# The first path and the end of the p correction regrouped in a FitzHugh-Nagumo sweep on eight cores

**Profiler page.** One profiled execution on the slowest core, in us unless ns is written; L12 is line 12 of the kernel. 1 busy time (PEld: TensorE's weight loads), 2 busy tenths in 40 slices (PEclk: granted clock), 3 DMA queues, 4 the chain that ended last, 5 costly groups with the idle time before them and its releaser, 6 DMA issues.

```text
span 99.6 us, 1678 instructions; the slowest of 8 cores (97.7 to 99.6 us)
## 1 busy us (share of the span) xinstructions
PE 62.9 (63%) x583; PEld 49.2 (49%) x583; DVE 65.0 (65%) x174; ACT 41.0 (41%) x107; POOL 11.4 (11%) x46
## 2 busy tenths in 40 slices
PE   5941000486889899800699998667699998022750
PEld 5930000266758787500699875434266787012320
DVE  0553179955255551779930668999679999999260
ACT  3940173032423706843950397589734000352000
POOL 7678960000000000000000000000000000000000
PEclk9998555555699999999556999999999999555555
DMA  1799820000000000000000000000000000000022
GB/s 27 28 348 314 258 105 0 0 3 7 3 0 0 0 7 0 0 0 0 0 0 7 0 0 0 0 0 0 0 0 10 0 0 0 0 0 0 0 105 105
DMA packets 1479, 3.31 MB, mean 33 GB/s; under 512 B 448, under 2 KB 576, under 8 KB 1344
## 3 DMA queue, kind: packets, MB, share of 16 engines
q1 hardware_dynamic: 864, 2.16, 7.9%
q0 software_dynamic: 320, 1.05, 3.6%
q10 hardware_dynamic: 288, 0.00, 0.1%
HBM read 2.69 MB, written 0.52 MB: 32 GB/s over the span
## 4 chain that ended last, share of the span: by engine, by line
DVE 26%; PE 15%; issue 7%; ACT 2%; DVEq 0%; ACTq 0%
PE sums L554 10%; DVE cubic L781 3%; DVE tanh_step L777 3%; DVE point L652 3%; DVE change L834 2%; PE sums L607 2%; ACT tanh_q L402 2%; PE sums L557 2%; DVE y L860 1%; DVE p_end L652 1%; DVE q_end L652 1%; DVE mean L652 1%; DVE y L873 1%; PE sums L602 1%; DVE p_end L795 1%
## 5 line engine op out<-in xcount | busy, mean ns | idle before, releaser
L554 PE MATMUL sums<-tanh_q,coup 128*128 128x128 f32 x64 | 10.2, 335 | 6.0 <-ACT tanh_q L402 6.0
L554 PEld LDWEIGHTS sums<-tanh_q,coup 128*128 128x128 f32 x64 | 10.0, 249 | 6.7 <-ACT tanh_q L402 6.2
L527 PE MATMUL sums<-tanh_z,coup_half 128*128 128x16 f16 (+3 forms) x96 | 4.2, 188 | 8.9 <-DVE coup_half L697 8.5
L443 PE MATMUL unread<-ones 128*128 128x128 f32 x54 | 8.8, 337 | 1.1 <-POOL ones L623 1.1
L443 PEld LDWEIGHTS unread<-ones 128*128 128x128 f32 x54 | 8.5, 248 | 1.3 <-POOL ones L623 1.1
L527 PEld LDWEIGHTS sums<-tanh_z,coup_half 128*128 128x128 f16 x96 | 3.9, 103 | 9.8 <-DVE coup_half L697 8.7
L355 ACT ACTIVATE tanh_z<-sums 128x128 f16<-128x128 f32 (+2 forms) x8 | 2.3, 288 | 14.9 <-PE sums L451 14.8
L402 ACT ACTIVATE tanh_q<-point 128x512 f32<-128x512 f32 x6 | 3.8, 630 | 9.7 <-DVE point L805 5.7
L570 PEld LDWEIGHTS sums<-tanh_step,coup_half 128*128 128x128 f16 x96 | 5.5, 98 | 3.3 <-DVE tanh_step L777 2.8
L720 DVE TENSOR_TENSOR_SCAN p_z<-keep_z,p_from_z,mixed 128x32 f16<-128x32 f32 (+2 forms) x16 | 3.3, 270 | 5.9 <-PE mixed L451 5.9
L570 PE MATMUL sums<-tanh_step,coup_half 128*128 128x128 f16 x96 | 6.4, 219 | 1.0 <-DVE tanh_step L777 1.0
(11 more groups left out here) (159 smaller groups left out, 155.1 us busy)
## 6 DMA issues: line engine op xcount, KB each, us to landing
coup<-coupling SPq DMA_DIRECT2D x1, 1024.0 KB
x_t<-x SPq DMA_DIRECT2D x2, 256.0 KB
out<-y SPq DMA_DIRECT2D x2, 256.0 KB, 2.0
eye<-identity SPq DMA_DIRECT2D x1, 64.0 KB, 2.4
pair_x<-x_pairs,row POOLq DMA_INDIRECT x4, 7.6
start<-cond_of ACTq DMA_DIRECT2D x1, 2.0 KB, 2.1
bias_t<-bias ACTq DMA_DIRECT2D x1, 2.0 KB
```

The lines of the kernel that those rows point to most:

```text
L443: t.matmul(unread[:], ones[:], ones[:], start=True, stop=True)
L527: t.matmul(sums_of(m, b)[:, c - cs.start], coup_half[:, j, P * c:P * (c + 1)], own["tanh"][:, j], start=r == 0 and c == j == 0, stop=False ...
L554: t.matmul(into[:, c], coup[:, j, P * c:P * (c + 1)], tanh_q[0][:, h, j], start=c == j == 0, stop=False)
```

**Starting point.**

| what | us |
|---|---|
| median of 3 runs (slowest core) | 101.49 |
| the profiled execution's own time | 101.76 |
| its span, core 6 (all cores: 97.7 to 99.6) | 99.6 |
| VectorE busy | 65.0 |
| TensorE busy (weight load 49.2 beside it) | 62.9 |
| ScalarE busy | 41.0 |
| GpSimd busy | 11.4 |

**Reference program.**

```python
# x: (8, 256, 512) = (batch, time T, neurons N); cond: (8, 512); coupling: (512, 512); bias: (512,)
x = x + gather_and_lerp(x, cond)        # along neurons: w0 * x[.., i0] + w1 * x[.., i0 + 1]
DT, EPSILON, ALPHA, BETA, CLAMP = 0.01, 0.08, 0.7, 0.8, 20.0
def derivative(q, p, drive):
    dq = q - q ** 3 / 3.0 - p + drive + tanh(q) @ coupling.T + bias
    dp = EPSILON * (q + ALPHA - BETA * p)
    return dq, dp
# q = p = cond; for each of 256 time steps: one RK4 step of (q, p) with drive = x[:, t],
# then both clipped to +-CLAMP; the trace of q is collected
x = x + q_trace
```

**Change tried.**

- Levels 16 and 8: p is no longer scanned chunk by chunk from a PSUM tile; one flat scan over all chunks reads the nodes, behind the node scan, and the next round reads it with three matmuls. The felt half of the node matmuls is left out in all rounds but the last.
- Level 16 has no slope matmuls, and level 8 none for the cell itself; their folds move from VectorE to GpSimd, which makes a lean term for p as well.
- Levels 4 and 2 are split by time, not by chunks: the second half's scan takes its first value from the first half, and the next round's first half starts behind the first scan alone. Banks alternate, and matmuls of later rounds are issued earlier. q's even points are written by VectorE in the clamp.
- p's end: the whole of p's new value, less the old one and less what lies beyond the clamp, is summed in PSUM by matmuls; ScalarE makes the clamp's two parts and copies the miss. VectorE's end_p is gone. The WARM_PATH matmuls (16) there are gone; 12 warm matmuls are put behind round 0's nodes, 6 ahead of the sweep.
- The y of the sweep is begun in stage 0. The fine change is added into the spread's PSUM bank by a matmul, the two coarse rounds accumulate in one bank, and the spread uses 7 smaller matmuls for each half in place of 4.
- The coupling is loaded in two transfers, both behind x; VectorE converts and folds the first half between the drive's chunks.

```diff
-            sp.dma_start(coup[:], coupling).then_inc(coup_loaded, 16)
+            sp.dma_start(coup[:, sets[0][1]], coupling[:, sets[0][1]]).then_inc(coup_loaded[0], 16)
+            sp.dma_start(coup[:, sets[1][1]], coupling[:, sets[1][1]]).then_inc(coup_loaded[1], 16)
...
 def parts(m):
-    return [(b, slice(b * NC // PARTS_OF[m], (b + 1) * NC // PARTS_OF[m])) for b in range(PARTS_OF[m])]
+    n = cells(m) // PARTS_OF[m]
+    return [(b, slice(b * n, (b + 1) * n)) for b in range(PARTS_OF[m])]
...
 ScalarE, behind stage 3:
+                for h in range(NB):
+                    act.wait_ge(p_turned[h], 1)
+                    a.activation(p_over[:, h], sums[h][1][:], ACT.Relu, scale=P_PSUM, bias=over_bias[:, 0:1]).then_inc(p_beyond_ready[h], 1)
+                    a.activation(p_under[:, h], sums[h][1][:], ACT.Relu, scale=-P_PSUM, bias=under_bias[:, 0:1]).then_inc(p_beyond_ready[h], 1)
+                for h in range(NB):
+                    act.wait_ge(p_off_ready[h], 1)
+                    a.activation(p_miss[:, :, after(h)], sums[h][1][:], ACT.Copy, scale=P_PSUM).then_inc(p_miss_ready, 1)
...
 TensorE, first path:
+            for b in range(NB):
+                see(4, b)
+            pe.wait_ge(gain_z_ready, BEFORE[4])
+            lay_sums(4, 1)
+            for b in range(NB):
+                pe.wait_ge(tanh_z_ready, BEFORE[4] + b + 1)
+                couple_z(4, b, every)
+                slow(4, b)
+                close(4, b).then_inc(sums_z_ready, 1)
+            pe.wait_ge(square_z_ready, BEFORE[4])
+            lay_pair(5, 0)
+            pe.wait_ge(bend_z_ready, BEFORE[4])
+            lay_rest(5, 0)
+
+            see(5, 0)
...
+            stay_warm(WARM_SWEEP)
...
 TensorE, end of the sweep:
-                stay_warm(WARM_PATH)
-                pe.wait_ge(p_miss_ready, NB)
-                for j in range(CELL):
-                    m = t.matmul(p_sums, eye_brief[:], middle(p_miss, 1 + j), start=j == 0, stop=j == CELL - 1)
+                            t.matmul(sums[h][1][:], kept_eye[:], p[:, :, steps(h)], start=False, stop=False, skip_group_check=True).then_inc(p_turned[h], 1)
+                for h in range(NB):
+                    own_p = sums[h][1][:].rearrange("p c t -> p (c t)")
+                    pe.wait_ge(p_beyond_ready[h], 2)
+                    t.matmul(sums[h][1][:], next_eye[:], p[:, :, after(h)], start=False, stop=False, skip_group_check=True)
+                    t.matmul(own_p, over_eye[:], p_over[:, h].rearrange("p c t -> p (c t)"), start=False, stop=False, skip_group_check=True)
+                    t.matmul(own_p, under_eye[:], p_under[:, h].rearrange("p c t -> p (c t)"), start=False, stop=True, skip_group_check=True).then_inc(p_off_ready[h], 1)
+                for h in range(NB):
+                    pe.wait_ge(p_miss_ready, h + 1)
+                    for j in range(CELL):
+                        m = t.matmul(p_sums[:, :, h * CELLS // NB:(h + 1) * CELLS // NB], eye_brief[:], middle(p_miss, h * TB + 1 + j, CELLS // NB),
+                                     start=h == j == 0, stop=False, skip_group_check=True)
                 m.then_inc(p_summed, 1)
+                pe.wait_ge(change_ready, 1)
+                for b, cs in sets:
+                    t.matmul(spread[b], eye_brief[:], change[:, cs, 1:], start=True, stop=False, skip_group_check=True)
...
 GpSimd:
+            pool.wait_ge(level_ready, 1)
+            for m, of in ((4, drive_of[4]), (2, drive_of[2]), (1, drive)):
+                g.tensor_tensor(slope_of[m][:], of[:, :, 0::2], of[:, :, 1::2], ALU.subtract).then_inc(slopes_ready, 1)
...
 VectorE, first path:
-                for b, cs in parts(m):
-                    dve.wait_ge(rest_z_ready, BEFORE[r] + b + 1)
-                    for c in range(cs.start, cs.stop):
-                        s = v.tensor_tensor_scan(p_to[:, c, 1:], own["keep"][:], felt_of(r, b)[:, c - cs.start], own["p_from"][:, c:c + 1], ALU.mult, ALU.add)
-                    s.then_inc(p_z_ready, 1)
+            def slow_scan(m, wait, node=None):
+                dve.wait_ge(*wait)
+                v.tensor_tensor_scan(flat(of_level[m]["p"]), flat(of_level[m]["keep"]), flat(node or of_level[m]["node"]), 0.0, ALU.mult, ALU.add).then_inc(p_z_ready, 1)
...
+            for b in range(NB):
+                slow_z(b)          # four scans of p over one half, out of PSUM
+                bend(LAST, b)
+            gain_at(LAST, 0)
+            node_scan(LAST, 0)
+            settle(0)              # clamp, into q's even points
+            middle_points(0)       # q's odd points
+            gain_at(LAST, 1)
+            v.tensor_copy(of_level[2]["gain"][:, 1, :, 0], q[:, :, TB]).then_inc(lapped, 1)
+            dve.wait_ge(lapped, 3)
+            node_scan(LAST, 1)
+            settle(1)
+            middle_points(1)
...
 VectorE, sweep:
-            def end_p(h):
-                dve.wait_ge(p_part_ready[h], 1)
-                dve.wait_ge(p_turned[h], 1)
-                axpy(p_end[:, h], sums[h][1][:], P_PSUM, p_end[:, h]).then_inc(p_end_ready[h], 1)
-                ...clamp, p_miss...
+                    if k == 0:
+                        for c in range(NC):
+                            m = v.scalar_tensor_tensor(y[:, c], drive[:, c], bias_t[:, c:c + 1], q[:, c, 1:], ALU.subtract, ALU.add)
+                        m.then_inc(y_begun, 1)
                 for h in range(NB):
-                    if h:
-                        for done in range(NB):
-                            end_p(done)
                     couple(STAGES - 1, h)
...
-                for c in range(NC):
-                    m = v.scalar_tensor_tensor(y[:, c], drive[:, c], bias_t[:, c:c + 1], q[:, c, 1:], ALU.subtract, ALU.add)
-                m.then_inc(y_begun, 1)
                 feel(0)
...
-                for b, cs in sets:
-                    v.tensor_tensor(y[:, cs], y[:, cs], change[:, cs, 1:], ALU.add).then_inc(y_begun, 1)
                 feel(1)
```

More of the change, by code:

```diff
@@ L146, in program @@
         for m, tiles in of_level.items():
[L147 to L152, removed]
+            runs = [P, NC, cells(m) + 3] if m >= 8 else [P, NB, NC, cells(m) // NB + 1]
+            for name, shape, kind in (("growth", runs, FP32), ("gain", runs, FP32), ("node", runs, FP32 if m == 2 else FP16),
+                                      ("tanh", [P, NC, cells(m)], FP16), ("square", [P, NC, cells(m)], FP32),
+                                      ("half_growth", [P, NC, cells(m)], FP32), ("bend", [P, NC, cells(m)], FP16)):
+                tiles[name] = sb(f"{name}_z{m}", shape, kind)
+            if m >= 8:
+                tiles["keep"] = sb(f"keep_z{m}", runs)
+                tiles["p"] = sb(f"p_z{m}", runs, FP16)
+        p_from = sb("p_from", [P, NC])
+        p_keep = sb("p_keep", [P, cells(2) // NB])
+        p_brief = sb("p_brief", [P, NC, cells(2) + 1], FP16)
         p_node = sb("p_node", [P, NC, cells(2) + 1])
@@ L175, in program @@
         p_miss = sb("p_miss", [P, NC, T + 1], BF16)
-        change, p_change = (sb(n, [P, NC, T + 1]) for n in ("change", "p_change"))
+        change = sb("change", [P, NC, T + 1], FP16)
+        p_change = sb("p_change", [P, NC, T + 1])
         cell_growth, cell_felt, p_cell_kept, p_cell_felt, p_cell = (sb(n, [P, NC, CELLS + 1]) for n in (
             "cell_growth", "cell_felt", "p_cell_kept", "p_cell_felt", "p_cell"))
[L181 to L184, removed]
+        cell_change = [sb(f"cell_change{i}", [P, NC, CELLS + 1], FP16 if i == ROUNDS - 1 else FP32) for i in range(ROUNDS)]
+        half_cell_growth, seen, seen_more = (sb(n, [P, NC, CELLS]) for n in ("half_cell_growth", "seen", "seen_more"))
+        turn, p_pair = (sb(n, [P, NC, CELLS], BF16) for n in ("turn", "p_pair"))
+        step_brief = sb("step_brief", [P, NC, CELLS], FP16)
         norm_tmp = sb("norm_tmp", [P, NC, T])
@@ L212, in both_of @@
[L212 to L216, removed]
-        def rest_of(r, b):
[L219 to L226, removed]
+            n = cells(m) // PARTS_OF[m]
@@ L365, in _ @@
[L365 to L369, removed]
+                    a.activation(own["half_growth"][:, :, ks], own["square"][:, :, ks], ACT.Exp, scale=-0.5, bias=size[m // 2][:, 0:1]).then_inc(half_growth_z_ready, 1)
@@ L465, in nodes, with lay_pair @@
-            def nodes(to, cs, r, first, copies=1):
-                m, was = SCHEDULE[r], SCHEDULE[max(r - 1, 0)]
-                node = of_level[was]["node"]
-                def moving(ks):
-                    some = node[:, cs, ks]
+                     slope_of[m][:, :, half].unsqueeze(3).to_broadcast([P, NC, half.stop - half.start, 2]), start=False, stop=False)
+            def lay_pair(r, b):
+                m, ks = SCHEDULE[r], parts(SCHEDULE[r])[b][1]
+                halves(pair_of(r, b), ks, m, DT / 2, True)
+                if m <= 4:
+                    by_cell(pair_of(r, b), ks, m)
@@ L542, in _, with see @@
-            pe.wait_ge(coup_loaded, 16)
```

(114 more changed lines are left out.)

465 lines of the change are left out of this document (256 added, 209 removed).

**Effect.** Change in run time: -15.8%.

The changed kernel takes 85.63 us (median of 4 runs, 85.09 to 85.88) against 101.56 us beside it (4 runs, 101.12 to 102.04); the ratio is 0.8424, 95% interval 0.8366 to 0.8481. It is faster by 15.9 us, 2.6 us better than the forecast of 88.2 us and near the low end of its range.

A forecast was written before the change was run, and what follows sets the result against it. Bound by a chain of short dependent steps in the first path and by VectorE in the sweep. Gains of 6.5 + 2 + 3.6 + 2.3 - 0.5 = 13.9 us gave 87.6 us, set to 88.2 for unseen waits, range 85.2 to 92.5.

The forecast's parts named there:

- First path up to level 4: Rounds up to level 4: fewer matmuls and flat scans off the path take some 3 us from them.
- Last level: Last level, from 36.5 us to q's first block at 47.2: another 3 to 4 us go.
- it can start behind half a level: Last level: split by time halves, it starts behind half a level; its remaining work needs about 7.5 us.
- Stage 0: Sweep's stage 0: the clock should stay up, 2.8 us less on TensorE, counted as 2 us.
- VectorE would then take over: Stage 0: VectorE, with the second half and y still to make, becomes the bound, so 2 us are counted.
- the short idle stretch: Ahead of stage 0: TensorE's idle time shrinks from 6.00 to about 1 us, so its clock should stay up.
- End of p: End of the sweep: both end_p, from 78.55 to 82.12, leave VectorE's chain, 3.6 us.
- ScalarE and TensorE finish p barely in time: End of the sweep: ScalarE and TensorE should finish p_miss beside the change scan, barely in time.
- The end: Kernel's end: y into stage 0, two additions of change, extra adds and part of the spread go, 2.3 us together.
- 0.5 given back: Kernel's end: the matmuls of change stand ahead of the turn matmuls and may cost 0.5 us.
- 0.6 us taken off for waits not seen: Whole kernel: a little of the gain taken off for unseen waits between engines, 87.6 us becoming 88.2.
- a second sweep: Rougher first path or FP16 change leaves the test above its bound; time near 140 us; chance of slower 0.04.

**Why the prediction was right on the direction and most of its parts, and 2.6 us too high.**

The forecast was 88.2 us, the kernel took 85.6 (101.6 before). The mechanism held: the time is a chain of short dependent steps, and the change took steps and waits off it. **The main cause of the 15.9 us is VectorE's path: work and waits that stood ahead of the next dependent step were removed, or moved to where VectorE waits or to other engines.** With p's end finished by VectorE again, the kernel took 89.4 us, 3.7 us more; with the two time halves made to wait for each other again in the last level and at the start of the sweep, 89.6 us; with p's odd points and two folds put back ahead of the steps that don't need them, 88.6 us. These costs can't be added up, as the last two contain a fall of TensorE's clock in stage 0. Between the same marks of both timelines (medians over the cores) the kernel lost 16.6 us; about 5 of them, named below, no run isolates.

1. *First path up to level 4: about 3 us forecast, 5.4 measured (level 4's first scan ends at 30.3 us, at 35.7 before; medians over the cores).* This is the term that was mis-sized. I counted fewer matmuls and p's scans. Put back alone, the scans gave 1.2 us back, and the removed slope matmuls of the rounds 1 to 3 gave 0.8, all of them in one round. Two folds of 1.0 us ahead of round 1's bend gave 0.44 us back; the forecast had left the folds out. That is 2.4 of 5.4. Round 0 ended 0.5 us earlier in this profile, but the runs with other things undone put its end anywhere up to the old place, so this half is not sure. The order in which the slope matmuls are laid, undone by itself, cost nothing that shows (0.1 us). The other 2.5 us were not isolated. Some 1.3 of them lie in round 4, which took 4.36 us and takes 2.77, 0.28 of the difference being p's scans. The kernel before issued more slope matmuls and double-width node matmuls there. Round 3's node scan and the node matmuls that read it, before and then after:

```profile
31.09 0.43 DVE L742 TENSOR_TENSOR_SCAN node_z<-growth_z,gain_z 128x132 f16<-128x132 f32 x1
32.41 0.61 PE L451 MATMUL sums<-node_z,guess_eye 128*128 128x64 f16 x8
```

```profile
27.87 0.45 DVE L886 TENSOR_TENSOR_SCAN node_z<-growth_z,gain_z 128x140 f16<-128x140 f32 x1
28.37 0.40 PE L477 MATMUL last_sums<-node_z,guess_eye 128*128 128x64 f16 x4 [0.19 <-DVE node_z L886]
```

TensorE began 0.89 us behind the end of the scan, now 0.05 us behind it, on all cores alike. How much of the 0.84 us was on the path is not shown: with the slope matmuls laid late the nodes began 0.38 us behind the scan, and the round took only 0.1 us longer.

2. *Last level: 3 to 4 us forecast, 3.3 measured.* Right, but not mainly for the reason given first, that it can start behind half a level: made to wait for both halves of level 4 again, the level took 0.5 us longer. The larger part is what no longer stands ahead of q's first block: with p's odd points put back ahead of the gain the level took 1.86 us longer, 1.18 of it waiting for ScalarE. What remains, about 1 us, agrees with the second half's gain and scan (0.40 and 0.69 us before), which now come later; that is read from the rows and wasn't undone.
3. *Stage 0: 2 us forecast, 2.1 measured.* TensorE's first block took 3.84 us where it had taken 6.49 on the profiled core, as the granted clock stayed at full speed (2.4 GHz); over the eight cores it was 3.84 against 5.27 to 6.55. That VectorE would then take over is nearly right: with y taken out of stage 0, its second point came 0.5 us earlier and VectorE waited 1.02 us for TensorE, so both are near the bound. The reason that I gave for the clock, the short idle stretch, is only half of it: without the six warm matmuls TensorE was idle for 2.0 us ahead of the block instead of 0.66, and the clock fell on four of eight cores. Stage 0 took 1.2 us longer on those, and the kernel 86.7 us, 0.9 us more by its ratio, with intervals that just touch.
4. *End of p: 3.6 us forecast, 3.6 measured.* With it on VectorE again, the stages 1 to 3 took 22.1 us instead of 18.5. The forecast had ScalarE and TensorE finish p barely in time, and that was right too: the matmuls on p's miss end at 72.72 us and the operation that reads them starts at 72.75.
5. *The end: 2.3 us less 0.5 given back forecast, 2.2 measured.* By the rows the matmuls that add the change, ahead of the turn matmuls, gave nothing back: the turn matmuls end at 73.54 us, and the sum they go into also waits for p_pair, ready at 73.56. y's move was worth 1.26 us here and cost 0.5 us in stage 0; undone, the kernel took 86.3 us, 0.65 us more by its ratio, with intervals that overlap a little. The other 1.0 us of the end (additions of change, the spread) was not undone by itself.
6. *0.6 us taken off for waits not seen.* One came: round 0's node scan took 1.07 us instead of 0.30 on six of eight cores, held by a fold that the change had moved to GpSimd; with the folds on VectorE again it took 0.32 us on all eight. That kernel took 84.9 us, which the runs don't tell from 85.6. The wait was outweighed by point 1.

The way to slower that was named, a second sweep, didn't occur: the timeline has the stages once. The chance of 0.95 for faster was in order; the range held the time only near its low end, because a forecast by terms that had been seen left out the small ones in the rounds.

**What to carry to other kernels.**

In a kernel of short dependent rounds, list for each engine what stands in its queue ahead of the next dependent operation but isn't needed by it: here p's odd points with their wait were worth 1.9 us in the last level, more than the 1.2 us of the scans of four rounds, and cost 0.5 us in stage 0, where they went. Work off the path can be moved into another engine's wait, but only up to the length of that wait; beyond it, it counts in full, as y did with 0.5 of its 1.6 us. A gap of TensorE ahead of a heavy stage costs twice, by the wait and by the clock behind it, and on eight cores the unluckiest one counts.

**What the runs showed of the hardware.**

- Ahead of stage 0, behind equal idle stretches of 2.0 us, TensorE kept full clock on four cores and fell to half clock on four; behind 2.54 us it fell on three of eight, behind 3.07 us on all eight, behind 0.66 us on none. So a single core's trace doesn't tell whether a gap is safe. The length of the stretch isn't the only difference between these kernels: the 2.0 us had no warm matmuls ahead of them, the others had six.
- A VectorE scan with both inputs in SBUF, issued 0.14 us behind a GpSimd tensor operation of 1.03 us, took 1.07 us instead of 0.32, and with GpSimd's folds gone it took 0.32 us on all cores. The Trainium skill, "SBUF — State Buffer", section "Who interferes with whom", says that a DVE instruction (VectorE) with two SBUF inputs contends with a GpSimd instruction that reads SBUF, that the shared port pair is an exclusive lock, and that issue order decides who blocks. The trace agrees: the scan ended 0.18 us behind the fold, and on the two cores where it began 0.25 us ahead of the fold it took 0.46 and 0.47 us.
- The same VectorE work, moved in time, shifts the whole kernel by its length where VectorE is the chain: the stages 1 to 3 took 18.50 to 18.53 us in all nine kernels that leave them alone, and 22.09 us with the end of p back.
